# Eviction of the second head's attention output moved from ScalarE to VectorE

**Profile.** How to read it: one execution, slowest core, us unless ns; L and a number is a source line. 1 busy time by engine, 2 the same in 40 slices (tenths; PEclk the granted TensorE clock), 3 DMA queues, 4 the chain that set the end, 5 groups by cost and what they waited for, 6 DMA issues and landing times.

```text
span 4393.2 us, 60807 instructions; the slowest of 8 cores (4382.4 to 4393.2 us)
## 1 busy us (share of the span) xinstructions
PE 3632.3 (83%) x18816; PEld 1351.4 (31%) x18816; DVE 1529.7 (35%) x3657; ACT 2770.5 (63%) x2977; POOL 68.9 (2%) x134
## 2 busy tenths in 40 slices
PE   4788888887888888886788888888788888888868
PEld 1333333312333333331333333333133333333223
DVE  3333333353432333335432222323543222222353
ACT  3677777733368777773337777777334887887621
POOL 0000000000000000000000000000000000000000
PEclk8999999978999999997899999999689999999979
DMA  4000000010010000001221000000100200100101
GB/s 113 13 15 13 18 13 6 6 30 6 8 32 15 18 13 13 6 8 32 77 84 35 18 13 13 13 6 8 32 1 9 38 13 13 18 8 10 28 15 63
DMA packets 33079, 97.79 MB, mean 22 GB/s; under 512 B 5384, under 2 KB 5512, under 8 KB 31232
## 3 DMA queue, kind: packets, MB, share of 16 engines
q0 software_dynamic: 17600, 44.13, 6.5%
q1 hardware_dynamic: 15168, 49.79, 3.3%
HBM read 120.99 MB, written 17.02 MB: 31 GB/s over the span
## 4 chain that ended last, share of the span: by engine, by line
PE 55%; ACT 23%; issue 8%; DVE 6%; DVEq 4%; ACTq 3%; DMA 1%; SPq 0%
ACT s_pbuf L620 21%; PE psC L628 10%; PE psC L635 6%; PE psA L608 5%; PE psD L474 5%; PE psA L867 4%; PE psE L474 4%; PE psB L608 4%; DVEq L157 4%; ACTq L157 2%; PE psE L575 2%; PE psD L575 2%; PE psD L381 2%; PE psE L510 2%; PE psE L381 2%
## 5 line engine op out<-in xcount | busy, mean ns | idle before, releaser
L620 ACT ACTIVATE s_pbuf<-psA,s_negbb 128x1024 bf16<-128x1024 f32 x1024 | 1139.9, 1113 | 428.8 <-PE psA L614 396.2
L620 ACT ACTIVATE s_pbuf<-psB,s_negbb 128x1024 bf16<-128x1024 f32 x1024 | 1138.9, 1112 | 217.1 <-PE psB L614 185.6
L628 PE MATMUL psC<-s_pbuf,s_vaug 128*128 128x512 bf16 x2048 | 783.5, 383 | 391.5 <-ACT s_pbuf L620 340.7
L635 PE MATMUL psC<-s_pbuf,s_vaug 128*128 128x512 bf16 x2048 | 779.2, 380 | 4.8 <-DVE s_sumsT L658 4.8
L628 PEld LDWEIGHTS psC<-s_pbuf,s_vaug 128*128 128x128 bf16 x2048 | 196.0, 96 | 932.5 <-issue 932.5
L614 PE MATMUL psA<-s_qt,s_kt 64*128 64x512 bf16 x1024 | 398.7, 389 | 0.0
L608 PE MATMUL psA<-s_qt,s_kt 64*128 64x512 bf16 x1024 | 398.7, 389 | 0.0
L614 PE MATMUL psB<-s_qt,s_kt 64*128 64x512 bf16 x1024 | 398.3, 389 | 0.0
L608 PE MATMUL psB<-s_qt,s_kt 64*128 64x512 bf16 x1024 | 398.3, 389 | 0.0
L386 ACT CAST s_xnT<-psD 128x512 bf16<-128x512 f32 x128 | 73.5, 574 | 465.9 <-PE psD L381 465.9
L474 PE MATMUL psD<-s_xnT,s_wpool 128*128 128x512 bf16 x1024 | 273.3, 382 | 13.1 <-ACT s_xnT L386 13.1
(11 more groups left out here) (143 smaller groups left out, 3615.7 us busy)
## 6 DMA issues: line engine op xcount, KB each, us to landing
s_xbuf<-x SPq DMA_DIRECT2D x32, 512.0 KB, 9.0
y<-s_xbuf SPq DMA_DIRECT2D x32, 512.0 KB, 2.6
s_rexp<-hbm_rr SPq DMA_DIRECT2D x56, 256.0 KB, 3.5
s_wpool<-base POOLq DMA_DIRECT2D x8, 1024.0 KB, 12.7
s_wpool<-wq_a POOLq DMA_DIRECT2D x16, 256.0 KB, 3.9
s_wpool<-wk_a POOLq DMA_DIRECT2D x16, 256.0 KB, 3.9
s_wpool<-wv_a POOLq DMA_DIRECT2D x16, 256.0 KB, 3.9
s_wpool<-wo_a POOLq DMA_DIRECT2D x2, 2048.0 KB, 24.6
```

Source lines behind the costliest of these rows:

```text
L620: P.op("scalar", lambda q, ps=ps, kpar=kpar, hg=hg: q.activation(pbuf[:, kpar * 1024:(kpar + 1) * 1024], ps[:, 0:1024], AF.Exp, bias=negbb ...
L628: P.op("tensor", lambda q, kt=kt, kpar=kpar, par=par: q.matmul(psC[0:128, 0:512], vaug[:, par * NT * 192 + kt * 192:par * NT * 192 + kt * ...
L635: P.op("tensor", lambda q, kt=kt, kpar=kpar, par=par: q.matmul(psC[0:128, 512:1024], vaug[:, par * NT * 192 + kt * 192 + 64:par * NT * 192 ...
```

**Timings so far.**

| | us |
|---|---|
| time, median of 2 runs | 4541.24 (4466.54 to 4615.94) |
| the profiled execution's own time | 4394.79 |
| its span, slowest core | 4393.2 |
| TensorE matmul busy | 3632.3 (83%) |
| ScalarE busy | 2770.5 (63%) |
| VectorE busy | 1529.7 (35%) |
| exponentials (L620), 2048 in all | 2278.8 |
| the two copies out of psC (L649, L652), 128 each | 74.0 and 74.3 |

**Computes.**

```python
x = x + attn_a(layernorm(x))   # 16 heads of 64, S = 2048, D = 1024
x = x + ffn(layernorm(x))      # base linear + top-2 LoRA experts
x = x + attn_b(layernorm(x))
x = x + ffn(layernorm(x))
# attention, per head:
p = softmax(q @ k.T / 8)       # over 2048 keys
out = (p @ v) -> heads concatenated -> @ Wo
```

**Change tried.** The second copy out of psC is issued to VectorE instead of ScalarE. Its keys and its place in the program's order are as before, so on VectorE it stands ahead of the two transposes.

```diff
                 P.op("scalar", lambda q, hg=hg, qg=qg: q.copy(
                     aoT[0:64, hg * 2048 + qg * 512:hg * 2048 + (qg + 1) * 512], psC[0:64, 0:512]),
                     reads=["psC0"], writes=[f"aoT.{hg}"], tag=f"{tag}.aev0.{hg}.{qg}")
-                P.op("scalar", lambda q, hg=hg, qg=qg: q.copy(
+                P.op("vector", lambda q, hg=hg, qg=qg: q.tensor_copy(
                     aoT[64:128, hg * 2048 + qg * 512:hg * 2048 + (qg + 1) * 512],
                     psC[64:128, 512:1024]),
                     reads=["psC1"], writes=[f"aoT.{hg}"], tag=f"{tag}.aev1.{hg}.{qg}")
```

**Effect.** The kernel now needs 2.8% more time.

The changed kernel takes 1.0285 times as long as before (95% interval 1.0271 to 1.0299). Its median is 4522.11 us over 11 runs; before, measured beside it, 4449.14 us over 10. The executions scatter because some had a lower granted clock on one die; the ratio compares the undisturbed ones, which lie at 4518 to 4523 us against 4393 to 4396. The profiled spans are 4518.2 and 4393.2 us, 125 us apart.

What follows compares the result with a forecast made beforehand. TensorE's restart at 128 query-group ends was set by ScalarE before, then delayed by VectorE's longer chain. Losses of 13, 13 and 5 us less 15 us credit gave about 15 us slower: 4555 us, range 4420 to 4600.

Steps and rivals of the forecast that it cites:

- the copy waits through the shared key: Query group's end: both copies write one key, so VectorE's copy waits for ScalarE's first, 0.58 us, with the transposes behind.
- the chain's length: VectorE after the last value matmul: 0.58 + about 0.65 + 0.71 + 0.70 and gaps, about 2.8 us, against about 1.5.
- ScalarE's relief: Query group's end: 0.58 us less on ScalarE, exponential about 0.4 us sooner; at most 74 us, mostly lost, 15 us credited.
- what the late chain costs: Second head's first value matmul: 128 ends at 0.1 us, 13 us; 20 ends with VectorE late at 0.65 us, 13 us.
- The term at the layer's end: Attention layer's end: TensorE waits directly for VectorE's chain, 4 times, 1.2 us each added, 5 us.
- The rival: At nearly every end fillers cover VectorE's longer chain: 128 x 0.35, 45 us less, 4496 us; over 2% faster: chance 0.03.

**Why the direction was right and the size far off.**

The forecast was slower by about 15 us, 0.3%, with 5% for a loss of over 2%. Measured is a loss of 2.85%, 125 us between the profiled spans.

**The range held by luck.** The forecast of 4555 us, range 4420 to 4600, contains the measured median of 4522. But it started from 4541 us, the median of two executions that took 4467 and 4616 us, while the ratio starts from 4393 to 4396. From there the forecast's own sum gives about 4410 us, outside its own range and 110 us below what the changed kernel takes.

**Main cause.** VectorE's in-order chain at the end of each query group starts 1.33 us later (medians: first transpose 1.96 us after the last exponential, 0.63 before), and what stands at its end, above all the evictions of the fillers' banks, holds TensorE; the clock then falls more often. (Fillers are the matmuls of the next projections between the attention's own; psD and psE are their banks.) On a core whose trace is complete TensorE's waits for those evictions rose by 59 us and its waits for the transposes by 47. Three runs show it. With both copies on ScalarE and only the first transpose made to wait for them, the kernel took 1.0273 of before, without any more work on VectorE. With psC read as early as before and only the end of VectorE's chain lengthened by about 1.5 us, it took 1.0448 (1.041 by the profiled spans). With the change kept but the end of the chain cut by about 1.0 us, 1.0107; that kernel leaves out most of the normalisation.

**Right: the copy waits through the shared key.** The forecast read from the program that both copies write one key, so that VectorE waits for ScalarE and the transposes stand behind. In the trace VectorE is idle 464 us ahead of its copy, released by ScalarE's. Most of that is time in which it had nothing to do anyway: before, it was idle 416 us ahead of its first transpose. With a key of its own for that copy the kernel took 1.0155, so the wait is worth 1.3 of the 2.85%.

**Right: the chain's length.** Forecast were 2.8 us from the last value matmul to the end of the transposes, against 1.5 before, hence 1.3 us; the transposes ended at 3.40 and 2.08 us after the last exponential, 1.32 us apart. The copy was put at about 0.65 us and took 0.695. The Trainium skill, "VectorE: DVE Perf Modes", in its section on the TRN2 errata, gives a formula for copies out of PSUM; worked out for 512 columns, (120 + 512) / 0.96 GHz, it gives an estimate of 658 ns. The trace's 695 ns is what counts here.

**Right, but it was not all: ScalarE's relief is lost.** The next first exponential did start 0.2 us sooner on average, half of the 0.4 us forecast, but the fourth started 0.76 us later. ScalarE worked 73 us less and stood idle 213 us more ahead of the exponentials.

**The step that failed: what the late chain costs.** The forecast priced it only at the next value matmul: 0.1 us at each of 128 ends, 0.65 us at 20 of them, 26 us together. It took VectorE's late queue as harmless once psC was free. But behind the two transposes stand the reciprocals, two more transposes and then the evictions of psD and psE, and the fillers that TensorE meets two or three key tiles later need those banks. TensorE's waits for them rose from 29.2 to 87.9 us; no term of the sum stood for that. The waits at psC for the transposes rose by 47 us (19.6 to 66.5), of which the forecast had 26. The waits for exponentials shrank by 51 us (340.7 to 290.0), but TensorE as a whole did not gain it: in the distances between ends it was idle 65 us more.

**Missing too: the clock.** The forecast had no term for it. With 12 stretches at 1.2 GHz in the attention layers before and 41 after, 147 us more at half speed, up to half of the 129 us lost there goes with the clock: distances between one group's last exponential and the next one's that ran at 2.4 GHz throughout grew by 0.51 us, times 124 is 63 us, and 66 us are left, of which about 16 are longer stalls. The distances with such a stretch are those where TensorE had stood still more: 2.80 us idle on average in the 8 us after the last exponential, 1.48 us in the others (core 1). The Trainium skill, "TensorE: Matmul & The Clock Gate", in its section on the HAM clock gate, says that the array's clock is halved by default and that activity releases it. By that rule more idle time brings more slow stretches, and the traces agree: 12, 22, 29, 30, 37, 41 and 58 stretches in the kernels at 1.000, 1.011, 1.016, 1.019, 1.027, 1.029 and 1.045. That is a correlation. One run goes further: with scores matmuls repeated ahead of the stall in the changed kernel, the stretches fell from 41 to 22 and the slow time from 191 to 106 us. It took 1.048 all the same, since the repeats cost 0.85 us in each group. So slow stretches become fewer when TensorE stands still less and works more at these ends; which of the two counts, one such run does not tell.

**The term at the layer's end** was small as forecast: 5.4 us against 5.

**The rival** was that ScalarE's gain comes through at nearly every end, 45 us less. The gain reached the first exponential and no further.

**What stays open** is the exact split between the late release of psC and the late evictions. With the end of the chain cut 1.1% was left, but that end was still 0.3 us late. The effects don't add: an end 1.5 us late with psC released in time, and without ScalarE's relief, costs 4.1 to 4.5%, more than the whole change with 1.3 us.

**What to carry to other kernels.**

An operation put on an engine's queue delays everything behind it there, not only the readers of the same buffer: follow the queue to its next instruction that another engine waits for, here the evictions several operations on, and price the delay there. When a move splits two writes of one key between engines, look for the wait that the bookkeeping makes of it; 1.3 of 2.85% were that wait, though the two copies touch different rows. And an engine at 35% busy can be the one that matters for a few microseconds after each stage's end; count from the stage's own timeline, and for TensorE add what a lower granted clock costs after a longer stall.

**What the runs showed of the hardware.**

- The loss in time was about twice the stall: between the ends TensorE was idle 65 us more and the time grew by 124 us (core 1). At full clock a query group grew by 0.51 us, on average by 1.04 us (core 2). Most of the difference goes with stretches at 1.2 GHz, which began after ends where TensorE's idle time had grown (in the end shown from 1.78 to 2.64 us within 8 us, in several pieces, the longest 1.39 us). On core 1 the longest single idle time between such an end and the fall was 2.0 us on average and never over 2.6 us.
- The cost rises steeply with the delay. The end of VectorE's chain 1.3 us later gave 41 slow stretches and a span 125 us longer, 1.55 us later gave 58 and 180 us (that kernel has no relief on ScalarE, so the delay isn't the only difference).
- More matmuls ahead of the stall lowered the slow time, to 22 stretches with 106 us from 41 with 191, and cost more than they gave back: 1.048 against 1.0285.
- VectorE's transpose of 32x512 took 0.70 us from SBUF in bf16 and 0.70 to 0.71 us from PSUM in f32; the narrower type brought nothing.
